# A fused attention and FP4 FFN kernel: new orders of work in both stages, and a sum of squares moved from GpSimd to VectorE

### What is the reference?

```python
# x: [32, 2048, 1024]; Wq, Wk, Wv: [1024, 1024]; w_gate, w_up: [2816, 1024]; w_down: [1024, 2816]
def attn(x):
    q, k, v = x @ Wq.T, x @ Wk.T, x @ Wv.T
    fk = rfft(k); fk = fk / (abs(fk) + 1e-8)
    fq = rfft(q); fq = fq / (abs(fq) + 1e-8)
    fkv = cumsum(fk * rfft(v), axis=-2)            # along the sequence
    return x + irfft(fkv * conj(fq), n=1024)

def fp4_linear(x, w):          # both sides quantized to FP4 in blocks of 16, and dequantized
    return fp4_quant_dequant(x) @ fp4_quant_dequant(w).T

def ffn(x):
    h = silu(fp4_linear(x, w_gate)) * fp4_linear(x, w_up)
    return fp4_linear(h, w_down)

x = x + attn(layernorm(x))
x = x + ffn(layernorm(x))
```

### Which lines change?

In the attention stage, the addition of squares (usum) goes from GpSimd's list to VectorE's, after the first half of the weight quantization. TensorE's list gets cum after the v projection, and carry after the inverse. In the FFN stage, the input tiles get a fifth buffer; statistics and normalization of the input run two tiles ahead; the loads are issued earlier in the iteration; the residual of tile t-2 opens VectorE's iteration; and the quantization of h is cut into halves a and b, with products of later chunks between them.

```diff
-    NX = 4
+    NX = 5
@@ ffn_sync
-        for t in range(min(NX - 1, NT)):
+        for t in range(min(3, NT)):
             xload(t)
...
         for t in range(NT):
             if t + 1 < NT:
                 xT(t + 1)
+            if t + 3 < NT:
+                xload(t + 3)
             hT(t, 0)
             hT(t, 1)
             hT(t, 2)
-            if t + NX - 1 < NT:
-                xload(t + NX - 1)
@@ ffn_gpsimd
         stats2(0)
+        stats2(1)
         for t in range(NT):
-            if t + 1 < NT:
-                stats2(t + 1)
-            if t >= 1:
-                store(t - 1)
+            if t >= 2:
+                store(t - 2)
+            if t + 2 < NT:
+                stats2(t + 2)
+        store(NT - 2)
         store(NT - 1)
@@ ffn_scalar
         xnorm(0)
+        xnorm(1)
         for t in range(NT):
-            silu(t, 0)
-            if t + 1 < NT:
-                xnorm(t + 1)
-            for j in range(1, NJ):
+            for j in range(NJ):
                 silu(t, j)
+                if j == 2 and t + 2 < NT:
+                    xnorm(t + 2)
@@ ffn_vector
-        def hquant(t, m):
+        def hquant_a(t, m):
             o, w = SEC[m]
             n = 3 * t + m
             v.wait_ge(s_h, NJ * t + 2 * m + 2)
             if n >= 1:
                 v.wait_ge(s_hqz, 7 * n)
             quant_a(v, hf[m][:, 0:w], hbm, hsd, hiv, hn[:, 0:w], w, s_hqz, 7 * n)
+
+        def hquant_b(t, m):
+            o, w = SEC[m]
+            n = 3 * t + m
...
         xquant_b(0)
+        xstats(1)
         for t in range(NT):
-            nxt = t + 1 < NT
-            if nxt:
-                xstats(t + 1)
+            if t >= 2:
+                tail(t - 2)
+            if t + 1 < NT:
+                xquant_a(t + 1)
             hmul(t, 0)
-            if nxt:
-                xquant_a(t + 1)
+            if t + 1 < NT:
+                xquant_b(t + 1)
             hmul(t, 1)
-            if nxt:
-                xquant_b(t + 1)
+            if t + 2 < NT:
+                xstats(t + 2)
             hmul(t, 2)
-            hquant(t, 0)
+            hquant_a(t, 0)
             hmul(t, 3)
+            hquant_b(t, 0)
             hmul(t, 4)
-            hquant(t, 1)
+            hquant_a(t, 1)
             hmul(t, 5)
-            hquant(t, 2)
-            if t >= 1:
-                tail(t - 1)
+            hquant_b(t, 1)
+            hquant_a(t, 2)
+            hquant_b(t, 2)
+        tail(NT - 2)
         tail(NT - 1)
@@ gpsimd
-        def usum(t):
-            g.wait_ge(s_sq, t + 1)
-            g.tensor_tensor(uu[:, :, 1:512], uu[:, :, 1:512], uu[:, :, 513:1024],
-                            ALU.add).then_inc(s_ua, 1)
...
-            if i < NT:
-                usum(i)
@@ vector
+        def usum(t):
+            v.wait_ge(s_sq, t + 1)
+            v.tensor_tensor(uu[:, :, 1:512], uu[:, :, 1:512], uu[:, :, 513:1024],
+                            ALU.add).then_inc(s_ua, 1)
...
             for j in js[:1]:
                 wq_a(j)
+            if i < NT:
+                usum(i)
             if 1 <= i <= NT:
                 wmul(i - 1)
@@ tensor
                 proj(i, "q", PSA[(4 * i + 1) % 3], s_q)
-            if 1 <= i <= NT:
-                cum(i - 1)
-            if i < NT:
                 if i >= 3:
                     pe.wait_ge(s_x2, i - 2)
                 proj(i, "v", PSA[(4 * i + 2) % 3], s_v)
             if 1 <= i <= NT:
-                carry(i - 1)
+                cum(i - 1)
             if i >= 2:
                 ...
                 inverse(i - 2)
+            if 1 <= i <= NT:
+                carry(i - 1)
```

### What did one profiled run look like?

How to read it: one execution, slowest core, us unless ns; L and a number is a source line. 1 busy time by engine, 2 the same in 40 slices (tenths; PEclk the granted TensorE clock), 3 DMA queues, 4 the chain that set the end, 5 groups by cost and what they waited for, 6 DMA issues and landing times.

```text
span 3277.4 us, 44159 instructions; the slowest of 8 cores (3263.3 to 3277.4 us)
## 1 busy us (share of the span) xinstructions
PE 2974.9 (91%) x13688; PEld 1353.3 (41%) x13688; DVE 2570.4 (78%) x3778; ACT 979.2 (30%) x1059; POOL 670.9 (20%) x778
## 2 busy tenths in 40 slices
PE   7888899989998885999999999999999999999998
PEld 2333344334443332444444444444444444444443
DVE  4478788777877785888888888888888888888886
ACT  2455555565565651111111111111111111111110
POOL 0355554454455540000000000000000000000000
PEclk9999988998899997999999999999999999999999
DMA  7356666677766556222222222222222222322221
GB/s 219 87 139 141 145 144 143 158 155 140 152 152 153 137 128 204 66 69 60 69 72 60 69 70 59 72 66 63 71 63 67 69 60 71 70 60 69 70 60 52
DMA packets 571433, 325.38 MB, mean 99 GB/s; under 512 B 519104, under 2 KB 525248, under 8 KB 570816
## 3 DMA queue, kind: packets, MB, share of 16 engines
q1 hardware_dynamic: 551616, 253.34, 35.5%
q0 software_dynamic: 18432, 67.12, 5.5%
q10 hardware_dynamic: 1152, 2.10, 0.2%
HBM read 127.96 MB, written 78.64 MB: 63 GB/s over the span
## 4 chain that ended last, share of the span: by engine, by line
DVE 49%; issue 22%; PE 18%; ACT 4%; POOL 3%; DVEq 2%; DMA 1%; SPq 1%; POOLq 0%; ACTq 0%
PE psa L833 7%; DVE hn L223 7%; PE psa L869 7%; DVE hbm L215 6%; DVE hf L376 4%; DVE hiv L221 3%; ACT xf L327 2%; DVE hn L230 2%; DVE hn L228 2%; DVE xbm L215 2%; DVE xr L393 2%; DVE qbm L215 2%; PE psa L822 2%; DVE w L763 2%; DVE wx L764 1%
## 5 line engine op out<-in xcount | busy, mean ns | idle before, releaser
L433 PE MATMUL psa<-wgT,xqT 128*128 128x512 f16 (+1 forms) x3072 | 1103.9, 367 | 148.5 <-DVE hf L376 121.0
L436 PE MATMUL psa<-wuT_sb,xqT 128*128 128x512 f16 (+1 forms) x3072 | 1100.5, 367 | 0.0
L451 PE MATMUL psd<-wdT_sb,hqT 128*128 128x512 f16 x2816 | 619.7, 380 | 5.1 <-DMA hqT<-hq 5.1
L336 ACT ACTIVATE sil<-psa 128x512 f32<-128x512 f32 (+1 forms) x384 | 208.7, 557 | 1312.8 <-PE psa L436 1311.9
L433 PEld LDWEIGHTS psa<-wgT,xqT 128*128 128x128 f16 x3072 | 304.2, 99 | 497.0 <-issue 198.9
L436 PEld LDWEIGHTS psa<-wuT_sb,xqT 128*128 128x128 f16 x3072 | 304.2, 99 | 318.6 <-issue 21.0
L451 PEld LDWEIGHTS psd<-wdT_sb,hqT 128*128 128x128 f16 x2816 | 275.7, 98 | 325.4 <-issue 7.6
L312 POOL DMA_DIRECT2D out<-xr x64 | 40.2, 628 | 1800.4 <-DVE xr L393 1770.2
L376 DVE TENSOR_TENSOR hf<-sil,psa 128x512 f32<-128x512 f32 (+1 forms) x384 | 239.2, 637 | 26.3 <-ACT sil L336 25.5
L869 PE MATMUL psa<-a,wT 128*128 128x512 f16 x1024 | 253.9, 405 | 1.9 <-DMA wT<-w 1.9
L833 PE MATMUL psa<-g_v,xlnT 128*128 128x512 f16 x1024 | 249.3, 400 | 0.0
(11 more groups left out here) (81 smaller groups left out, 3245.0 us busy)
## 6 DMA issues: line engine op xcount, KB each, us to landing
x<-x SPq DMA_DIRECT2D x64, 512.0 KB, 6.6
x2spill<-x POOLq DMA_DIRECT2D x64, 512.0 KB, 5.8
xr<-x2spill SPq DMA_DIRECT2D x64, 512.0 KB, 3.2
out<-xr POOLq DMA_DIRECT2D x64, 512.0 KB, 3.0
qraw<-wg SPq DMA_DIRECT2D x22, 512.0 KB, 5.1
qraw<-wu SPq DMA_DIRECT2D x22, 512.0 KB, 6.1
qraw<-wd SPq DMA_DIRECT2D x16, 512.0 KB, 5.4
wuT<-qT SPq DMA_DIRECT2D x22, 256.0 KB, 2.9
```

Of the source, the lines that this page charges most:

```text
L336: s.activation(sil[n % 3][:, 0:w], PSA[n % 3][:, 0:w], ACT.Silu).then_inc(s_sil, 1)
L433: pe.matmul(PSA[n % 3][:, 0:w], xqT[r][:, kk, :], WgT[:, kk * DFF + o: kk * DFF + o + w], start=(kk == 0), stop=(kk == 7))
L436: mm = pe.matmul(PSA[n % 3][:, 512:512 + w], xqT[r][:, kk, :], WuT[:, kk * DFF + o: kk * DFF + o + w], start=(kk == 0), stop=(kk == 7))
L451: mm = pe.matmul(PSD[:, hh * 512:(hh + 1) * 512], hqT[r][:, gk, :], WdT[:, gk * D + hh * 512: gk * D + (hh + 1) * 512], start=(gk == 0), s ...
```

### What were the times without the change?

| | us |
|---|---|
| median of 3 runs | 3284.41 |
| lowest, highest | 3274.21, 3284.44 |
| the profiled execution | 3278.92 |
| its span, slowest core (core 5) | 3277.4 |
| spans of all cores | 3263.3 to 3277.4 |
| busy: TensorE (PE) | 2974.9 (91%) |
| busy: VectorE (DVE) | 2570.4 (78%) |
| busy: ScalarE (ACT) | 979.2 (30%) |
| busy: GpSimd (POOL) | 670.9 (20%) |

### Did it help?

Change in run time: -7.6%.

The changed kernel takes 3031.39 us (median of 4 runs, 3020.9 to 3049.21) against 3282.82 us in the same comparison (median of 4): ratio 0.9245, 95% interval 0.9188 to 0.9301.

A forecast was written before the change was run, and what follows sets the result against it. The prediction took both long stages to be held by a loop of waits between VectorE and TensorE. From 3284 us it subtracted 65 us for attention and 100 us for the FFN, and said 3120 us, range 3050 to 3210.

The forecast's parts named there:

- both terms: The two predicted savings: 65 us in the attention stage and 100 us in the FFN stage.
- Attention: VectorE would set the pace: Attention: with the inverse ahead of the carry, VectorE's wait can vanish; VectorE then needs more per tile than TensorE's 14.7 us.
- Attention: 65 us, from 1.3 us in each of 50 tiles: Attention: a tile falls from 17.0 to about 15.7 us, 1.3 us less, in some 50 tiles: 65 us.
- 0.5 us that the addition of w loses: Attention, VectorE: about 0.5 us a tile lost by w's addition while GpSimd adds, saved once VectorE takes the sum.
- 15.7 us: Attention: the expected time of a tile after the change, against 17.0 us before.
- Tiles at about 0.81: Attention at a clock of 0.81: a tile takes 17.85 us of TensorE alone and gains nothing.
- FFN: 100 us, from a wait of 1.9 us a tile: FFN: TensorE's wait for hf, about 1.9 us in each of 64 tiles, 121 us, of which 100 us were counted.
- 29.1 us: FFN: TensorE's expected need per tile after the change, setting the pace where a tile took 31.0 us.
- The 27.7 us that the prediction gave VectorE: FFN: VectorE's expected need per tile after the change, below TensorE's 29.1 us.
- FFN: which edit did it: FFN: normalizing two tiles ahead and splitting the quantization were named together, with 100 us counted for the stage.
- The way to a slower time: a lower clock for a TensorE that never pauses: FFN: clock of 0.81 for about two thirds, tiles of 36 us, total about 3360 us; slower had chance 0.07.

### Why was the prediction wrong: right causes, both terms too small?

The main cause of the gain is that two chains across engines were cut. In attention, TensorE no longer holds the inverse transform behind the carry, which must wait for VectorE; VectorE's wait of 2.5 us a tile for the inverse vanished, and the tile went from 16.99 to 15.40 us at full clock. In the FFN, the input is normalized two tiles ahead, so that VectorE no longer waits 2.5 us a tile for it; TensorE then never pauses, and the tile went from 30.91 to 28.51 us. On the slowest core the first brought 84.9 us and the second 152.4 us, 237.3 us in the two profiled executions, where the prediction had 65 and 100 us (the medians are 251 us apart).

**Attention: VectorE would set the pace.** The prediction said that the wait for the inverse would vanish and that VectorE would then set the tile. So it was. With TensorE's old order put back and the sum of squares left on VectorE, the few tiles at full clock took 17.85 to 18.3 us, more than the 16.99 us before the change: the sum's move by itself does harm, and the gain needs the order.

**Attention: 65 us, from 1.3 us in each of 50 tiles.** It was 84.9 us. The needs that the prediction listed were 14.5 us for VectorE, plus 1.2 us for the sum, less 0.5 us that the addition of w loses while GpSimd adds. They make 15.2 us; it then said 15.7 us without a reason. The 0.5 us was a mean over two kinds of tiles. This is w's addition in the kernel before, core 5, first at a granted clock of 1.00 (194 to 382 us), then at 0.81 (780 to 850 us):

```profile
L766 DVE TENSOR_TENSOR w<-w 128x511 f16<-128x511 f16 x11 | 4.6, 416 | 0.0
```
```profile
L766 DVE TENSOR_TENSOR w<-w 128x511 f16<-128x511 f16 x4 | 6.5, 1614 | 0.0
```

At full clock it lost nothing. There VectorE's need was 17.0 us less a wait of 2.6 us, 14.4 us; with 1.14 us for the sum (from its start to the next one's) that makes 15.5 us, and 15.40 us was measured. So a tile saved 1.59 us and not 1.3 us. The count of 50 moved as well. Tiles at about 0.81 took 17.85 us before and after, and gained nothing, as predicted; but the slowest core had 18 of them before and 8 after. Ten tiles at 17.85 us in place of 15.40 us would be some 24 us, so with an equal number the gain on that core would have been about 60 us, an estimate, and not far from 65 us. Why fewer were slowed is not shown. On cores 0 to 3, which had no such stretch, attention gained 92 to 98 us.

**FFN: 100 us, from a wait of 1.9 us a tile.** It was 152.4 us, and this is the step that failed most. The saving is the difference of two rounds, VectorE's 30.91 us and TensorE's 28.51 us, 2.40 us in each of 64 tiles (154 us), and all of it came. The prediction took the idle column of TensorE's rows in its place, which held 1.9 us a tile (121 us), and then counted 100 us of it without a reason. The column misses two things. The modelled end of the last matmul covers about 0.16 us of each pause: matmuls start 0.216 us apart, and one is shown as 0.38 us long. And after 15 of the 59 pauses between 1400 and 3240 us (44 of them 2.2 to 2.6 us long) the clock fell, and the matmuls behind it took 1.7 us longer in all, 0.4 us a tile on average. Together, 1.9 + 0.16 + 0.4 us make 2.5 us, near the 2.40 us that came back. This is TensorE in the kernel before, core 5: the matmuls behind a pause, then windows.

```profile
2031.80 0.38 PE L433 MATMUL psa<-wgT,xqT 128*128 128x512 f16 x1 [2.58 <-DVE hf L376]
...
2033.18 0.63 PE L433 MATMUL psa<-wgT,xqT 128*128 128x512 f16 x1
2033.61 0.63 PE L436 MATMUL psa<-wuT_sb,xqT 128*128 128x512 f16 x1
2034.04 0.63 PE L433 MATMUL psa<-wgT,xqT 128*128 128x512 f16 x1
...
2035.64 0.38 PE L433 MATMUL psa<-wgT,xqT 128*128 128x512 f16 x1
```
```profile
2031.50:2036.50 5.00, 4.70 (x14) 1.82 (x15) 4.58 (x8) 0.00 (x0) 0.00 (x0) 0.66 0.57 52
2036.50:2041.50 5.00, 5.00 (x33) 3.05 (x32) 4.58 (x8) 0.98 (x2) 0.00 (x0) 1.00 0.06 5
...
2061.50:2066.50 5.00, 4.45 (x24) 2.00 (x22) 4.77 (x7) 0.63 (x2) 0.00 (x0) 1.00 0.10 20
```

After a pause of 2.58 us the matmuls start 0.43 us apart, twice 0.216 us: the lower level, 1.2 GHz, for some 3 us, with a granted clock of 0.66 in that window. Since VectorE sets the round, this delay costs nothing; it eats most of the next pause, which is only 0.55 us in front of the matmul at 2062.70 us. So slow matmuls counted as work, and TensorE's need, which the prediction put at 29.1 us (the round less the idle column), was 28.51 us. The trace of before held this number: 124 matmuls of 512 columns 0.216 us apart and 16 of 256 columns 0.109 us apart make 28.5 us a tile. (The 27.7 us that the prediction gave VectorE does not follow from its rows, 31.0 - 2.5 = 28.5 us; no run shows that need by itself, since TensorE sets the round.) The Trainium skill, page "TensorE: Matmul & The Clock Gate", section "Wait — 56ns, not 53.3ns?", gives starts of 426.7 ns and 215.7 ns for 512 columns at its two levels; this trace agrees with 0.43 us and 0.216 us.

**FFN: which edit did it.** The prediction named both the lookahead and the split of the quantization. With the split undone the tile is 28.51 us at full clock, as with it, and TensorE waits for nothing; with the lookahead undone (and the loads and the residual in their old places with it) the tile is 30.45 us. The lookahead alone gives the whole gain, the split alone 0.46 us.

**The way to a slower time: a lower clock for a TensorE that never pauses.** The prediction feared 0.81 in two thirds of the FFN and 3360 us; by its own terms, 43 tiles of 36 us in place of 29.1 us on top of 3120 us, it would be about 3415 us. In the session of the result it didn't come: busy without a pause from 1400 to 3000 us, TensorE had a granted clock of 1.00. The variants ran in two later sessions, on two chips. On the first of these chips it came in part. With the split undone, TensorE never paused, cores 0 to 3 had 0.93 to 0.94 from 1400 to 2900 us, and their tiles had medians of 29.8 to 30.3 us. With the lookahead undone, TensorE paused, the same four cores had 0.99 to 1.00, and the tile was 30.45 us. So on that chip cutting the pause gained these cores 0.7 us a tile at most, and the lowest times of variants with the new order and the lookahead, 3292.6 and 3293.6 us, were hardly below the 3305.5 us of the kernel before. The feared 0.81 exists too: in one of nine executions on the second of these chips, cores 4 to 7 of the variant with the split undone had it as their mean over the whole 3551 to 3555 us. The kernel before had a similar execution there, with 0.84 on these cores and 3481 to 3520 us, so a low clock over a whole execution isn't tied to a TensorE without pauses.

**What stays open.** With the sum of squares back on GpSimd, VectorE waits for TensorE 1.7 us a tile at a clock of 0.91, and never for the norms, so at that clock the move was not needed for the gain. Whether it costs time at full clock was not measured: both experiments had a lower clock in attention, where TensorE sets the tile either way. TensorE's two moves in attention, cum behind the v projection and carry behind the inverse, were undone only together, so their shares are not known; that the carry's is the one that counts is read from the chain of waits. Nor is it shown what made the chips and sessions differ in clock, and so how much of the 7.5% another chip would give: in the second later session the variants with the new order and the lookahead were 5% below the kernel before in their lowest times.

### What carries over to other kernels?

When two engines wait for each other in turn, size the gain as the difference of two rounds, the one seen now and the free engine's own at full clock (count its matmuls times their spacing, 28.5 us here), not as the idle time of either engine's rows. Look for the operation that is held behind a wait only by its place in a list, here the inverse behind the carry and the normalization behind the silu of the same tile, and move that first; splitting the work of the waiting engine came to nothing once the wait was gone.

### What did the runs show of the hardware?

- Pauses of 2.2 to 2.6 us in a TensorE that was otherwise busy were followed, in 15 of 44 cases between 1400 and 3240 us on one core before the change, by matmuls at the lower clock level (starts 0.43 us apart) for some 3 us.
- Three sessions had three different clocks for the same new attention order: 0.99 to 1.00 from 400 us on in the result's, 0.87 to 0.91 in the last one, 0.81 to 0.86 in the one between. In the FFN without pauses they had 1.00, 0.98 to 1.00 and 0.91 to 0.96. In the result's profile, the slowest core was slowed in attention (0.85 from 200 to 400 us, TensorE busy for 193.5 of 200 us) and not in the FFN (1.00, TensorE busy all the time).
- The addition of 128x1022 f32 elements took 1.218 us on VectorE and 2.474 us on GpSimd in the kernel before. Some of VectorE's additions of w (128x511, f16) ran beside it. On core 5 before, 25 of 64 began 0.15 us or more before GpSimd's sum ended. All of them ended 0.28 us after it, however early they had begun, and took 0.43 to 2.48 us; the other 39 took 0.41 to 0.42 us. VectorE's product w from PSUM (f32 and f16 in, f16 out) took 1.217 us with or without GpSimd's sum beside it.
